# Context product and output projection of an attention layer as plain float32 matmuls

### Which function is being tuned?

```python
mod = (silu(c) @ wmod).reshape(4, 6, 1, -1)            # sa, ca, ga, sb, cb, gb
ga, gb = (sign(g) * maximum(abs(g), 0.25) for g in (ga, gb))
h = layernorm(x) * (1 + ca) + sa
q, k, v = (h @ W.T for W in (Wq, Wk, Wv))
x = x + ga * (softmax(q @ k.T / sqrt(128)) @ v)
h = layernorm(x) * (1 + cb) + sb
probs = softmax(h @ router_w + router_b)               # keep the top 2 of 8
shared = gelu(h @ sw1 + sb1) @ sw2 + sb2
mixed = sum_e weight_e * (gelu(h @ rw1[e] + rb1[e]) @ rw2[e] + rb2[e])
x = x + gb * (shared + mixed)
```

### What was edited?

The context and the output projection take their operands unsplit, as one plain float32 matmul in place of three float32r ones. The transposed probabilities and the context are evicted once, by ScalarE, and n, the probabilities, the context and `wvg` are no longer split. `n_sb` holds all four batches; the expert stage's `t_hi` and `t_lo` get tiles of their own, and its `t_sb` lies in the tile of the transposed probabilities, where it lay in that of n before.

```diff
-        nh_sb = sb("nh_sb", [P, 4, T, D])
-        n_sb = nh_sb[:, 0:2]
-        ht = nh_sb[:, 2].rearrange("p t d -> p (t d)")
-        n_hi = sb("n_hi", [P, 2, T, D], F32R)
-        n_lo = sb("n_lo", [P, 2, T, D], F32R)
+        n_sb = sb("n_sb", [P, B, T, D])
+        ht = sb("ht", [P, S])[:]
-        pt_hi = sb("pt_hi", [P, HB, T, HT * P], F32R)
-        pt_lo = sb("pt_lo", [P, HB, T, HT * P], F32R)
-        ct_hi = sb("ct_hi", [P, HT * P], F32R)
-        ct_lo = sb("ct_lo", [P, HT * P], F32R)
+        pt_sb = sb("pt_sb", [P, HB, T, HT * P])
+        ct = sb("ct", [P, HT * P])
-        t_sb = nh_sb[:].rearrange("p a t d -> p a (t d)")
+        t_sb = pt_sb[:].rearrange("p a k q -> p (a k q)").rearrange("p (a s) -> p a s", a=SL)
+        t_hi = sb("t_hi", [P, SL, S], F32R)
+        t_lo = sb("t_lo", [P, SL, S], F32R)
...
-                normalise(0, b, x_sb, (n_transposed, n_hi_ready, n_lo_ready), b - 1, n_sb[:, b % 2], n_ready)
+                normalise(0, b, x_sb, (), 0, n_sb[:, b], n_ready)
-            def n_split_lo(b):                      # GpSimd, and its calls
-            def n_split_hi(b):                      # ScalarE, and its calls
-                act.activation(wvg_hi[:], wvg[:], ACT.Copy).then_inc(wvg_hi_ready, 1)
-                        pool.tensor_tensor(wvg_lo[:], wvg[:], full(wvg_hi[:]), ALU.subtract).then_inc(wvg_lo_ready, 1)
-            def pt_split_lo(n):                     # VectorE, and its calls
-            def c_split_lo(u):                      # VectorE, and its calls
...
-            def pt_split_hi(n):
+            def pt_evict(n):
                 u, i = divmod(n, HT)
                 act.wait_ge(p_transposed, n + 1)
                 if u >= 2:
                     act.wait_ge(context_ready, u - 1)
-                    act.wait_ge(pt_lo_ready, HT * (u - 1))
-                act.activation(pt_hi[:, u % 2, :, i * P:(i + 1) * P], t_ps[n % 2][:].rearrange("p (k q) -> p k q", k=T),
-                               ACT.Copy).then_inc(pt_hi_ready, 1)
+                act.activation(pt_sb[:, u % 2, :, i * P:(i + 1) * P], t_ps[n % 2][:].rearrange("p (k q) -> p k q", k=T),
+                               ACT.Copy).then_inc(pt_ready, 1)
-            def c_split_hi(u):
+            def c_evict(u):
                 act.wait_ge(context_ready, u + 1)
                 if u:
                     act.wait_ge(attention_ready, u)
-                    act.wait_ge(ct_lo_ready, u)
-                act.activation(ct_hi[:], c_ps[:, 0:HT * P], ACT.Copy).then_inc(ct_hi_ready, 1)
+                act.activation(ct[:], c_ps[:, 0:HT * P], ACT.Copy).then_inc(ct_ready, 1)
...
             def weigh(K):
...
+                elif K == HC:
+                    dve.wait_ge(context_ready, U)
...
             def context(u):
-                pe.wait_ge(n_hi_ready, b + 1)
-                pe.wait_ge(n_lo_ready, b + 1)
-                pe.wait_ge(pt_lo_ready, HT * (u + 1))
+                pe.wait_ge(n_ready, b + 1)
+                pe.wait_ge(pt_ready, HT * (u + 1))
...
                 for k in range(T):
-                    i = product(c_ps[:, 0:HT * P], (n_hi[:, b % 2, k], n_lo[:, b % 2, k]), (pt_hi[:, u % 2, k], pt_lo[:, u % 2, k]),
-                                start=(k == 0), stop=(k == T - 1))
+                    i = pe.matmul(c_ps[:, 0:HT * P], n_sb[:, b, k], pt_sb[:, u % 2, k], start=(k == 0), stop=(k == T - 1))
             def project_out(u):
...
-                    cs = slice(t * P, (t + 1) * P)
-                    i = product(o_ps[:, t * D:(t + 1) * D], (ct_hi[:, cs], ct_lo[:, cs]), (wvg_hi[:, b], wvg_lo[:, b]))
+                    i = pe.matmul(o_ps[:, t * D:(t + 1) * D], ct[:, t * P:(t + 1) * P], wvg[:, b], start=True, stop=True)
```

More of the change, by code:

```diff
@@ L114, in adaln_attention_moe @@
         wvg = wv_ga
-        wvg_hi = sb("wvg_hi", [P, B, D], F32R)
-        wvg_lo = sb("wvg_lo", [P, B, D], F32R)
         g_f = sb("g_f", [P, D])
@@ L172, in adaln_attention_moe @@
         act_sb = p_sb
-        t_sb = nh_sb[:].rearrange("p a t d -> p a (t d)")
-        t_hi = pt_hi[:].rearrange("p a k q -> p (a k q)").rearrange("p (a s) -> p a s", a=SL)
-        t_lo = pt_lo[:].rearrange("p a k q -> p (a k q)").rearrange("p (a s) -> p a s", a=SL)
+        t_sb = pt_sb[:].rearrange("p a k q -> p (a k q)").rearrange("p (a s) -> p a s", a=SL)
+        t_hi = sb("t_hi", [P, SL, S], F32R)
+        t_lo = sb("t_lo", [P, SL, S], F32R)
         out_sb = x_sb[:, 0:2]
@@ L212, in adaln_attention_moe @@
         g_split_steps = sem("g_split_steps")
-        wvg_hi_ready = sem("wvg_hi_ready")
-        wvg_lo_ready = sem("wvg_lo_ready")
         w_hi_ready = sem("w_hi_ready")
@@ L225, in adaln_attention_moe @@
         vrow_added = sem("vrow_added")
-        n_hi_ready = sem("n_hi_ready")
-        n_lo_ready = sem("n_lo_ready")
         n_transposed = sem("n_transposed")
@@ L238, in adaln_attention_moe @@
         p_transposed = sem("p_transposed")
-        pt_hi_ready = sem("pt_hi_ready")
-        pt_lo_ready = sem("pt_lo_ready")
+        pt_ready = sem("pt_ready")
         context_ready = sem("context_ready")
-        ct_hi_ready = sem("ct_hi_ready")
-        ct_lo_ready = sem("ct_lo_ready")
+        ct_ready = sem("ct_ready")
         attention_ready = sem("attention_ready")
@@ L382, in norm2 @@
                 normalise(1, b, x1_sb, (n2_transposed,), b, n2_sb[:], n2_ready)
-            def n_split_lo(b):
[L385 to L389, removed]
             def add_vrow(b):
@@ L411, in _ @@
             norm1(1)
-            n_split_lo(0)
             pool.wait_ge(late_in, 16)
@@ L422, in _ @@
                     add_vrow(b - 1)
-                    if u == 2:
-                        pool.wait_ge(wvg_hi_ready, 1)
-                        pool.tensor_tensor(wvg_lo[:], wvg[:], full(wvg_hi[:]), ALU.subtract).then_inc(wvg_lo_ready, 1)
-                    n_split_lo(b)
                 if u == U - 1:
@@ L455, in _ @@
             act.activation(silu_e[:], c_t, ACT.Exp, scale=-1.0).then_inc(silu_exp_ready, 1)
-            def n_split_hi(b):
[L458 to L462, removed]
             def ht_make(b):
@@ L533, in _ @@
             ht_make(0)
-            n_split_hi(0)
             q_split_hi(0)
@@ L542, in _ @@
                     if u:
-                        pt_split_hi(HT * (u - 1) + i)
+                        pt_evict(HT * (u - 1) + i)
                     if i == 0 and not first and b + 1 < B:
@@ L547, in _ @@
                         exps(HT * u + i)
-                    if i == 0 and first and 0 < b < B:
-                        n_split_hi(b)
                     if i == 0 and u == U - 2:
@@ L554, in _ @@
                 if u >= 2:
-                    c_split_hi(u - 2)
+                    c_evict(u - 2)
                 if u == 0:
@@ L561, in _ @@
                     act.activation(vrow[:], c_ps[:].rearrange("p (b d) -> p b d", b=B), ACT.Copy).then_inc(vrow_ready, 1)
-                if u == 1:
-                    act.wait_ge(wvg_ready, 1)
-                    act.activation(wvg_hi[:], wvg[:], ACT.Copy).then_inc(wvg_hi_ready, 1)
                 if 2 <= u < U:
@@ L586, in split_hi @@
                     act.wait_ge(weighed_ready, weighed(K))
-                if K % 2 == 0 and K < SL:
-                    act.wait_ge(context_ready, U - 1 + K // 2)
                 if K >= SL:
@@ L611, in _ @@
             gelus(1)
-            c_split_hi(U - 1)
+            c_evict(U - 1)
             for K in range(B * NK):
@@ L675, in row_max @@
                 dve.tensor_reduce(nmax[:, n // T, n % T:n % T + 1], s_ps[n % 2][:], AX.X, ALU.max, negate=True).then_inc(row_max_ready, 1)
-            def pt_split_lo(n):
[L678 to L683, removed]
-            def c_split_lo(u):
[L686 to L689, removed]
             def row_sums(u):
@@ L869, in _ @@
                         q_split_lo(b + 1)
-                    pt_split_lo(HT * (u - 1))
                     aside(u)
@@ L873, in _ @@
                         ht_split_lo(b + 1)
-                    pt_split_lo(HT * (u - 1) + 1)
                     aside(u)
@@ L879, in _ @@
                 if u >= 2:
-                    c_split_lo(u - 2)
                     aside(u)
@@ L893, in _ @@
             aside(U)
-            c_split_lo(U - 1)
             residual(U - 1)
@@ L981, in n_transposes @@
                 for t in range(T):
-                    i = pe.transpose(a_ps[:, t * P:(t + 1) * P], n_sb[:, b % 2, t], ident[:])
+                    i = pe.transpose(a_ps[:, t * P:(t + 1) * P], n_sb[:, b, t], ident[:])
                 i.then_inc(n_transposed, 1)
@@ L1007, in p_transposes @@
                 if n >= 2:
-                    pe.wait_ge(pt_lo_ready, n - 1)
+                    pe.wait_ge(pt_ready, n - 1)
                 else:
@@ L1017, in context @@
                 b = u // HB
-                pe.wait_ge(n_hi_ready, b + 1)
-                pe.wait_ge(n_lo_ready, b + 1)
-                pe.wait_ge(pt_lo_ready, HT * (u + 1))
+                pe.wait_ge(n_ready, b + 1)
```

(11 more changed lines are left out.)

### What does the profiler show before the change?

How to read it: one execution, slowest core, us unless ns; L and a number is a source line. 1 busy time by engine, 2 the same in 40 slices (tenths; PEclk the granted TensorE clock), 3 DMA queues, 4 the chain that set the end, 5 groups by cost and what they waited for, 6 DMA issues and landing times.

```text
span 186.8 us, 3105 instructions
## 1 busy us (share of the span) xinstructions
PE 165.8 (89%) x829; PEld 136.7 (73%) x829; DVE 160.4 (86%) x409; ACT 137.8 (74%) x259; POOL 72.5 (39%) x74
## 2 busy tenths in 40 slices
PE   0689989998967869994989999999999999999992
PEld 0678868987866658882768888888888888888870
DVE  2898799799699976979969899998899978889971
ACT  3147979985965852783587998989987888978862
POOL 3266459599999430999925700000000000000000
PEclk9999999999999985999699999999999999999999
DMA  5960000000000006600000580104901006501001
GB/s 191 398 274 2 0 0 4 2 0 2 4 0 0 2 7 214 235 0 0 2 0 5 152 300 10 50 0 111 322 23 56 4 4 232 219 0 56 0 5 56
DMA packets 6753, 13.73 MB, mean 74 GB/s; under 512 B 920, under 2 KB 1328, under 8 KB 6480
## 3 DMA queue, kind: packets, MB, share of 16 engines
q1 hardware_dynamic: 6736, 13.54, 20.7%
HBM read 12.42 MB, written 1.11 MB: 72 GB/s over the span
## 4 chain that ended last, share of the span: by engine, by line
PE 61%; DVE 21%; issue 7%; ACT 6%; POOL 3%; DMA 1%; ACTq 0%; DVEq 0%; POOLq 0%
PE bank L971 18%; PE bank L973 18%; PE bank L972 18%; DVE nmax L675 2%; DVE pt_lo L682 2%; DVE pt_lo L915 2%; DVE stats L635 2%; DVE nh_sb L655 2%; DVE x_sb L703 2%; PE bank L982 2%; DMA x_sb<-x 1%; PE bank L1063 1%; ACT h L518 1%; DVE pr L734 1%; POOL rstd L363 1%
## 5 line engine op out<-in xcount | busy, mean ns | idle before, releaser
L579 ACT ACTIVATE p_sb<-bank,late_sb 128x512 f32<-128x512 f32 x72 | 49.3, 684 | 6.1 <-PE bank L973 5.4
L593 ACT ACTIVATE pt_hi<-nh_sb 128x512 fp32r<-128x512 f32 x64 | 40.1, 627 | 12.6 <-DVE nh_sb L907 12.2
L915 DVE TENSOR_TENSOR pt_lo<-nh_sb,pt_hi 128x512 fp32r<-128x512 f32 x64 | 45.3, 708 | 3.1 <-ACT pt_hi L593 2.8
L971 PE MATMUL bank<-pt_hi,w_hi 128*128 128x512 f32 x72 | 30.1, 418 | 3.6 <-DVE pt_lo L915 3.5
L973 PE MATMUL bank<-h_hi,w_lo 128*128 128x512 f32 x72 | 29.5, 410 | 0.0
L971 PE MATMUL bank<-h_hi,w_hi 128*128 128x512 f32 x72 | 29.3, 406 | 0.0
L972 PE MATMUL bank<-h_lo,w_hi 128*128 128x512 f32 x72 | 29.1, 404 | 0.0
L972 PE MATMUL bank<-pt_lo,w_hi 128*128 128x512 f32 x72 | 29.0, 403 | 0.0
L973 PE MATMUL bank<-pt_hi,w_lo 128*128 128x512 f32 x72 | 28.8, 399 | 0.0
L907 DVE TENSOR_TENSOR nh_sb<-p_sb,wb_even 128x512 f32<-128x512 f32 x32 | 22.9, 717 | 2.9 <-ACT p_sb L579 1.5
L907 DVE TENSOR_TENSOR nh_sb<-p_sb,w_sb 128x512 f32<-128x512 f32 x32 | 22.0, 687 | 2.4 <-ACT p_sb L579 1.2
(11 more groups left out here) (143 smaller groups left out, 343.5 us busy)
## 6 DMA issues: line engine op xcount, KB each, us to landing
wb_even<-wt_dram SPq DMA_DIRECT2D x16, 256.0 KB, 5.4
w_sb<-wt_dram SPq DMA_DIRECT2D x16, 256.0 KB, 4.9
w_sb<-w SPq DMA_DIRECT2D x2, 1152.0 KB, 8.0
x_sb<-x SPq DMA_DIRECT2D x4, 256.0 KB, 4.4
out<-x_sb SPq DMA_DIRECT2D x3, 256.0 KB, 2.0
early_sb<-early SPq DMA_DIRECT2D x1, 386.0 KB, 3.3
out<-x_sb SPq DMA_DIRECT2D x2, 128.0 KB, 1.7
late_sb<-late SPq DMA_DIRECT2D x1, 205.5 KB, 4.0
```

The costliest lines, as they stand in the source:

```text
L579: act.activation(act_sb[:, K % SL], hid_ps[K % AHEAD][:], ACT.Gelu, bias=b1[:, k // HC, k % HC:k % HC + 1]).then_inc(gelu_ready, 1)
L593: act.activation(t_hi[:, K % SL], src[:, K % SL], ACT.Copy).then_inc(t_hi_ready, 1)
L915: dve.tensor_tensor(t_lo[:, K % SL], src[:, K % SL], full(t_hi[:, K % SL]), ALU.subtract).then_inc(t_lo_ready, 1)
L971: pe.matmul(ps, lhs[0], rhs[0], start=start, stop=False)
```

### How long did it take before?

| what | value |
|---|---|
| median of 3 runs | 187.99 us (186.82 to 188.72) |
| the profiled execution | 188.83 us, span 186.8 us |
| busy over the span | PE 89%, PEld 73%, DVE 86%, ACT 74%, POOL 39% |

### What was expected?

No engine alone bounds the attention passes; waits run mostly over VectorE, and later TensorE is nearly full. About 1 us more TensorE time leaves at most about 6 us; 4 to 5 won gives 183.5 us, range 179.5 to 188.5.

### Faster or slower?

Faster: a run takes 3.5% less time than it did.

| | before | after |
|---|---|---|
| median, us (4 runs each) | 188.32 (186.82 to 188.72) | 183.06 (181.44 to 184.76) |
| median of the fast runs, us | 188.32 (all 4) | 181.50 (2 of 4) |
| ratio of the fast runs, 95% interval | | 0.9652 [0.9558, 0.9746] |
| span of the profiled execution, us | 186.8 | 182.9 |
| TensorE starts the transposes of the first batch's router weights, us | 67.15 | 61.44 |

Two of the four runs after, the profiled one among them, were slow (184.76 and 184.55 us at a mean granted clock of 0.963, where the fast ones took 181.56 and 181.44 us at 0.987 and 0.986), and the ratio and every later time of a kernel are of fast runs. By the ratio the gain is 6.5 us on the mean of 188.05 before.

A forecast was written before the change was run, and what follows sets the result against it.

The forecast's parts named there:

- no engine alone was at its limit in the attention passes: Attention passes, about 20 to 67 us: from 50 to 60 us VectorE busy 9.79 of 10 us, TensorE 7.57.
- the waits ran mostly over VectorE: Chain of waits from 50 to 60 us runs mostly over VectorE; around 30 to 36 us over TensorE.
- TensorE would gain nothing: Context and projection, eight passes: 0.2 us saved and 0.3 lost a pass, about 1 us more TensorE time.
- 1.75 us for the context and 0.5 for the projection: Plain matmuls per pass: context 1.75 us, from 1.1 to 2.2, against about 1.45 before; projection 0.5 against 0.70.
- 4 to 5 us of a possible 6: Attention passes: TensorE's busy time leaves at most about 6 us; 4 to 5 won from VectorE and GpSimd's chain.
- 13.9 us of VectorE's time and 5.4 of GpSimd's: Residues removed: VectorE 10.6 us for transposed probabilities and 3.3 for context; GpSimd 5.4 for n, behind a ScalarE copy.
- reach the end almost whole: From about 90 us TensorE is busy 92.57 of 96 us, so the attention stage's gain reaches the end almost whole.
- nothing from the stretch at half clock: Half-clock stretch at 68 to 75 us: no gain counted, though the stretch may move.
- The way to the other side: Context at 2.2 us, 0.75 more on eight passes: TensorE carries 6 us, waits return 4; 190 us. Slower by over 1%: 0.14.

### Why was the prediction right?

The main cause of the gain (188.32 us before, 181.50 after in the runs that the ratio 0.9652 compares, 183.06 over all four) is the work that left the engines beside TensorE, VectorE's subtractions for the probabilities and the context and the split of n on ScalarE and GpSimd. With VectorE's subtractions put back alone (10.6 and 3.3 us of its time before), the kernel took 185.45 us, 4.0 more than after. With the split of n put back alone, it took 185.68 us, 4.2 more. With both back it took 187.14 us, 5.6 more, although the context and the projection were still plain matmuls.

The two halves add up where the expert stage is released, at the first batch's router weights' transposes on TensorE, which wait for VectorE's routing: these start 2.3 us later than after with the first put back, 2.8 with the second and 4.9 with both, of the 5.7 us between after and before. At the kernel's end 4.0 and 4.2 make only 5.6. Between lies a stretch at half clock, which had another place and length in each trace; why the end does not add up stays open.

Point by point:

- That no engine alone was at its limit in the attention passes, and that the waits ran mostly over VectorE: right. TensorE waited 5.3 us in them before and not at all after. But that was not where the gain was set: the wait for the routing grew from 1.7 to 2.9 us, so VectorE's chain set the time before and after. The copy and the subtraction sat in in-order programs, so they also delayed normalisations and routing that had nothing to do with the split.
- That TensorE would gain nothing: right. I forecast 1.75 us for the context and 0.5 for the projection, about 1 us more in all; the trace gives 1.73 and 0.45, and six passes took 0.87 us more than with three float32r matmuls in the same places, about 1.2 over eight. With those three the whole kernel took 182.72 us, not to be told from the kernel after.
- That 4 to 5 us of a possible 6 would come: right for the passes. Of the 5.7 us at the transposes 0.96 were won ahead of the passes, where the forecast counted nothing, and 4.75 in them. That 183.06 lies so near the forecast of 183.5 is partly luck: no run ended there, two took about 181.5 us and two about 184.7. The forecast did not say how much came from VectorE and how much from n, either. It counted 13.9 us of VectorE's time and 5.4 of GpSimd's; the runs show 2.3 us at the transposes for the larger work and 2.8 for the smaller. The 5.4 us on GpSimd stood ahead of the first batch's second normalisation, the way into the expert stage, which started at 41.83 us with them back and at 39.77 without, and TensorE waited 0.9 us for it. They also stood ahead of another GpSimd subtraction, for the expert stage, that a short VectorE instruction ahead of the routing's last steps had to sit out: it was done at 52.08 us with them back, at 49.29 without.
- That it would reach the end almost whole, with nothing from the stretch at half clock: right by the ratio, 6.5 us at the end for the 5.7 us at the transposes, but not in the run that was traced. There that stretch lasted 10.3 us against 6.8 before, and the span was 3.9 us shorter.
- The way to the other side, a context of 2.2 us at 190 us, did not come: its upper bound took twice the 0.275 us of a plain matmul of 128 columns, but that share of busy time held the tail of the last one; in the projection after, one takes 0.225 us, and twice that is close to the 0.43 measured for 256 columns.

The Trainium skill, page "FP8 and Floating Point Precision", section "TensorE Precision Notes", says that true float32 makes four passes through the array. The trace agrees roughly: 1.73 / 4 = 0.43 us for a plain matmul of 256 columns, beside 0.12 from start to start for a float32r one before (11 steps in 1.35 us), 3.5 times; at 128 columns it is 0.225 beside 0.12, only 1.9 times.

### What carries over to other kernels?

Count a split of operands by what it costs the other engines, and read each engine's program for what stands behind that work: 5.4 us on GpSimd, in front of the next stage's input and of VectorE's routing, were worth 2.8 us where the next stage starts, 13.9 us on VectorE 2.3. A change that makes TensorE's own work slightly longer can still start its next stage 5.7 us earlier. To test such a cause, put the removed work back with the same operands and the same length, and put back the halves singly and together; here 2.3 and 2.8 us made 4.9. Read that at the point where the next stage is released as well as at the end, where a stretch at half clock can hide some us.

### What did the runs show of the hardware?

- A plain float32 matmul leaves two records. For 128 columns the plain form is cheaper than three float32r matmuls (0.45 against 0.70 us for two products), for 256 columns dearer (0.43 against 0.37 us for one): the float32r matmul takes about 0.12 us from start to start at either width (0.70 / 6 and 1.35 / 11).
- VectorE's subtraction of 128x512 took 654 to 694 ns with one operand in a bank. With both in SBUF it took 675 ns at the shortest, 744 at the median and 1532 at the longest, and GpSimd's normalisation of n beside it rose from 1112 to 1309 ns. So about 0.27 us of the mean of 943 ns is time in which GpSimd held it up, an estimate from the mean and the shortest. The Trainium skill, page "SBUF — State Buffer", section "🔬 SBUF: two separate sides", says that a VectorE instruction with two SBUF inputs and a GpSimd instruction lock a shared pair of ports against each other, each for its whole length. The trace agrees: the longest subtraction, started 0.39 us behind GpSimd's normalisation, ended 0.54 us after it.
- A short VectorE instruction can take as long as the GpSimd instruction beside it has left. `ve` (128x4) takes 0.17 us where GpSimd is idle; beside GpSimd's `h_lo` it took 0.36 to 1.04 us, and in all eight traces it ended within 0.04 us of `h_lo`.
